# Side work of two batches laid out anew over the steps of a batched decoder layer; layer norms applied by ScalarE; GpSimd's adds in halves

### What does this kernel compute?

```python
def reference(x, ctx_512, ...):
    x = x + attn(layernorm(x), wq, wk, wv, wo)            # 16 heads of 16, causal, softmax over 256
    x = x + xattn(layernorm(x), ctx_512, ...)             # 16 heads against 1601 context rows of width 64, with rope
    x = x + ffn(layernorm(x), w_gate, w_up, w_down)       # 256 -> 1024 -> 256
    return x

def ffn(x, w_gate, w_up, w_down):                         # bitlinear: activations to 8 bits, weights to -1, 0, 1
    h = sigmoid(bitlinear(x, w_gate)) * bitlinear(x, w_up)
    return bitlinear(h, w_down)
```

### What was edited?

The side work is put on the steps by name and by engine (`A_PE`, `A_ACT`, ... and `D_PE`, `D_ACT`, ...) instead of by ticks common to all engines. The self-attention of batch b+1 begins at step 0 of batch b; a group of scores at step S has its exp at S+1, reciprocal and division at S+2, transpose at S+3. The feed-forward part of batch b-1 reaches from step 8 to step 50: its layer norm is at steps 9 to 13, its quantising at 20, its first transpose at 38. Eight masked query heads are written two a step, and the two instructions of the second quantising stand in different steps. ScalarE applies the layer norms (scale and bias, with the bias from two small GpSimd instructions a norm) instead of VectorE. GpSimd adds each `probs` buffer in two halves of 512 columns, each after its own exp. The inputs are loaded a batch earlier, the output of a batch is stored at the start of the batch after next. The two semaphores of each kind for `p_side` are counted over both kinds of work. The work ahead of the first batch and after the last one keeps its order.

```diff
--- before.py
+++ after.py
...
-A_TICKS = 22
-D_TICKS = 12
-
-D_AT = {8: (0,), 9: (1,), 10: (2,), 11: (3,), 12: (4,), 13: (5,), 14: (6,), 15: (7,), 16: (8,), 17: (9,), 19: (10, 11)}
...
-A_AT = {12: (0,), 13: (1,), 20: (2,), 21: (3,), 22: (4,), 23: (5,), 24: (6,), 25: (7,), 26: (8,), 27: (9,), 28: (10,), 29: (11,), 30: (12,), 31: (13,), 32: (14,), 33: (15,), 34: (16, 17), 35: (18,), 36: (19,), 37: (20,), 38: (21,)}
...
+HC_LINK = (15, 23)
+S_AT = (10, 12, 14, 16, 17, 19, 21, 22, 24, 26, 27, 29)
+T_LAG = 3
+
+
+def plan(**at):
+
+    steps = {}
+    for name, n in at.items():
+        steps.setdefault(n, []).append(name)
+    return steps
+
+
+A_PE = plan(x1T=2, kq=3, v=4, **{f"t{n}": S_AT[n] + T_LAG for n in range(GROUPS)}, **{f"pv{g}": S_AT[3 * g + 2] + T_LAG + 1 for g in range(4)},
+            **{f"s{n}": S_AT[n] for n in range(GROUPS)}, k0=33, k1=33, op=34, k2=35, k3=35, x2T=37)
+D_PE = plan(out0=8, out1=9, x3T=38, gu0=40, gu1=41, gu2=43, gu3=44, hT0=46, dn0=47, hT1=48, dn1=50)
+A_ACT = plan(x1=1, x1T=2, kq=3, v=4, qm0=4, qm1=5, qm2=6, qm3=7, **{f"e{n}": S_AT[n] + 1 for n in range(GROUPS)}, **{f"t{n}": S_AT[n] + T_LAG for n in range(GROUPS)},
+             **{f"pv{g}": S_AT[3 * g + 2] + T_LAG + 1 for g in range(4)}, k0=33, k1=33, k2=35, k3=35, x2=36, x2T=37)
+D_ACT = plan(x3=13, xq=35, x3T=38, g0=40, g1=41, g2=43, g3=44, hq0=45, hT0=46, hq1=47, hT1=48)
+A_DVE_FIRST = plan(**{f"r{n}": S_AT[n] + 2 for n in range(GROUPS)})
+A_DVE = plan(lna=0, **{f"m{n}": S_AT[n] for n in range(GROUPS)}, k0=33, k1=33, op=34, k2=35, k3=35)
+D_DVE = plan(out=9, lnf=14, xq=20, u0=40, u1=41, hs0=42, hm0=42, u2=43, hc0=44, u3=44, hs1=45, hm1=45, hc1=46, dn0=47, dn1=50)
+A_POOL = plan(lna=0, mask=8, **{f"n{n}": S_AT[n] + 2 for n in range(GROUPS)}, lnb=35)
+D_POOL = plan(lnf=10)
...
             def batch(b, bp):
-                if not last(b):
-                    load_x(b + 1, 1 - bp)
-                    load_kv(b + 1)
+                if b >= 2:
+                    store(b - 2)
                 for q in range(NQ):
                     if b or q:
                         inverses(*((b, q - 1) if q else (b - 1, NQ - 1)))
-                    if q == 1 and not first(b):
-                        store(b - 1)
+                    if q == 2 and b + 2 < NB:
+                        load_x(b + 2, bp)
+                        load_kv(b + 2)
                     if q < NQ - 1:
                         shift_row(b, q + 1)
                     elif not last(b):
                         shift_row(b + 1, 0)
 
             batches(sp, batch)
+            store(NB - 2)
...
                 pool.tensor_tensor(ln_rs[k][:, :], ln_ve[k][:, :], negp[:, :], ALU.pow).then_inc(ln_rstd[k], 1)
+                pool.wait_ge(ln_rstd[k], at(ln_rstd[k], b, 1))
+                for tt in range(TT):
+                    ins = pool.tensor_scalar(ln_nb[k][:, tt:tt + 1], ln_mv[k][:, tt, 0:1], ln_rs[k][:, tt:tt + 1], -1.0, ALU.mult, ALU.mult)
+                ins.then_inc(ln_bias[k], 1)
...
             def add(b, q, t):
 
+                a = acc[q % 2]
                 for s in range(2):
+                    cs = slice(s * QC, (s + 1) * QC)
                     pool.wait_ge(p_ready[s], at(p_ready[s], b, q * NK + t + 1))
-                a = acc[q % 2]
-                if t == 1:
-                    if b or q >= 2:
-                        sb_, sq = before(b, q, 2)
-                        pool.wait_ge(m_full[M_BANK["sum", sb_, sq]], M_NTH["sum", sb_, sq])
-                    pool.tensor_tensor(a[:, :], probs[:, slot(b, q, 0), :], probs[:, slot(b, q, 1), :], ALU.add).then_inc(add_pool, 1)
-                else:
-                    pool.wait_ge(add_pool, at(add_pool, b, q * N_POOL + t - 1))
-                    pool.tensor_tensor(a[:, :], a[:, :], probs[:, slot(b, q, t), :], ALU.add).then_inc(add_pool, 1)
-
-            def a_tick(b, bp, k):
-                if k == 0:
+                    if t == 1:
+                        if s == 0 and (b or q >= 2):
+                            sb_, sq = before(b, q, 2)
+                            pool.wait_ge(m_full[M_BANK["sum", sb_, sq]], M_NTH["sum", sb_, sq])
+                        pool.tensor_tensor(a[:, cs], probs[:, slot(b, q, 0), cs], probs[:, slot(b, q, 1), cs], ALU.add).then_inc(add_pool[s], 1)
+                    else:
+                        pool.wait_ge(add_pool[s], at(add_pool[s], b, q * N_POOL + t - 1))
+                        pool.tensor_tensor(a[:, cs], a[:, cs], probs[:, slot(b, q, t), cs], ALU.add).then_inc(add_pool[s], 1)
...
+            def norm_apply(b, k, src, dst):
+                act.wait_ge(ln_bias[k], at(ln_bias[k], b, 1))
+                for tt in range(TT):
+                    ins = act.activation(dst[:, tt, :], src[:, tt, :], ACT.Identity, scale=ln_rs[k][:, tt:tt + 1], bias=ln_nb[k][:, tt:tt + 1])
+                ins.then_inc(ln_done[k], 1)
...
+            def a_side(b, bp, name):
+                if name == "x1":
+
+                    act.wait_ge(side_full[A_BANK["x2T"]], a_at(b - 1, "x2T"))
+                    norm_apply(b, "a", x_in[bp], xn)
+                if name == "x2":
+                    act.wait_ge(side_full[A_BANK["x1T"]], a_at(b, "x1T"))
+                    norm_apply(b, "b", x1[bp], xn)
...
+                if name == "qm0":
+                    act.wait_ge(side_full[A_BANK["s11"]], a_at(b - 1, "s11"))
+                    act.wait_ge(side_full[D_BANK["dn1"]], d_at(b - 3, "dn1"))
+                if name[0:2] == "qm":
+                    h = 2 * int(name[2:])
+                    ins = q_heads(b, range(h, h + 2))
+                    if name == "qm3":
+                        ins.then_inc(side_out[A_BANK["qT"]], 1)
...
+                if name == "x3":
+                    act.wait_ge(out_stored, at(out_stored, b, 0))
+                    norm_apply(b, "f", x2, xn3)
...
-            def norm_apply(b, k, src, dst):
-                dve.wait_ge(ln_rstd[k], at(ln_rstd[k], b, 1))
-                for tt in range(TT):
-                    ins = dve.tensor_scalar(dst[:, tt, :], src[:, tt, :], ln_mv[k][:, tt, 0:1], ln_rs[k][:, tt:tt + 1],
-                                            ALU.subtract, ALU.mult)
-                ins.then_inc(ln_done[k], 1)
...
-                if k in (7, 9):
-                    tt = (k - 7) // 2
-                    link = 10 + 6 * tt
+                if name[0:2] == "hs":
...
-                    dve.tensor_tensor(col(12, tt), col(12, tt), col(6, tt), ALU.mult)
+                    dve.tensor_scalar(col(12, tt), col(12, tt), col(6, tt), None, ALU.mult).then_inc(f_chain, 1)
                     dve.tensor_scalar(col(14, tt), col(10, tt), wsc[:, 2:3], None, ALU.mult).then_inc(f_chain, 1)
-                    dve.wait_ge(f_chain, at(f_chain, b, link + 4))
-                    quantise(b, hb[tt][:, :], col(12, tt), link + 5).then_inc(f_hq, 1)
-                if k in (10, 11):
-                    tt = k - 10
-                    dve.wait_ge(d_full[D_BANK[f"dn{tt}"]], d_at(b, f"dn{tt}"))
+                if name[0:2] == "hm":
+                    tt = int(name[2:])
+                    dve.wait_ge(f_chain, at(f_chain, b, 9 + 8 * tt + 5))
+                    dve.tensor_scalar(hb[tt][:, :], hb[tt][:, :], col(12, tt), MAGIC, ALU.mult, ALU.add).then_inc(f_chain, 1)
+                if name[0:2] == "hc":
+                    tt = int(name[2:])
+                    dve.wait_ge(f_chain, at(f_chain, b, HC_LINK[tt]))
+                    dve.tensor_scalar(hb[tt][:, :], hb[tt][:, :], MAGIC - 128.0, MAGIC + 127.0, ALU.max, ALU.min).then_inc(f_hq, 1)
...
-            def a_tick(b, bp, k, d_before=None):
-                if k == 2:
-
-                    if d_before is not None:
-                        for bank in range(2):
-                            pe.wait_ge(d_out[bank], at(d_out[bank], d_before, D_PER[bank]))
-                    pe.wait_ge(a_out[A_BANK["x1T"]], a_at(b, "x1T") - 1)
+                ins.then_inc(side_full[A_BANK[f"pv{g}"]], 1)
+
+            def a_side(b, bp, name):
+                if name == "x1T":
+                    pe.wait_ge(side_out[A_BANK["x1T"]], a_at(b, "x1T") - 1)
...
-                for k in D_AT.get(n, ()) if not first(b) else ():
-                    d_tick(b - 1, 1 - bp, k)
-                for k in A_AT.get(n, ()) if not last(b) else ():
-                    a_tick(b + 1, 1 - bp, k, d_before=None if first(b) else b - 1)
+                for name in D_PE.get(n, ()) if not first(b) else ():
+                    d_side(b - 1, 1 - bp, name)
+                for name in A_PE.get(n, ()) if not last(b) else ():
+                    a_side(b + 1, 1 - bp, name)
...
```

More of the change, by code:

```diff
@@ L106 @@
 N_DVE = NK - 1 - N_POOL
-A_USES = [("x1T", 0), ("kT", 1), ("qT", 0), ("v", 1)]
-for _n in range(12):
-    A_USES.append((f"s{_n}", 0))
+GROUPS = 12
+A_BANK = {"x1T": 0, "kT": 1, "qT": 0, "v": 1, "op": 0, "x2T": 1, "k0": 0, "k1": 1, "k2": 0, "k3": 1}
+A_BANK |= {f"s{n}": 0 for n in range(GROUPS)} | {f"t{n}": 1 for n in range(GROUPS)} | {f"pv{g}": 1 for g in range(4)}
```

(205 more changed lines are left out.)

348 lines of the change are left out of this document (157 added, 191 removed).

### Where does the old version spend its time?

How to read it: one execution, slowest core, us unless ns; L and a number is a source line. 1 busy time by engine, 2 the same in 40 slices (tenths; PEclk the granted TensorE clock), 3 DMA queues, 4 the chain that set the end, 5 groups by cost and what they waited for, 6 DMA issues and landing times.

```text
span 1901.2 us, 23262 instructions
## 1 busy us (share of the span) xinstructions
PE 1649.8 (87%) x7930; PEld 1011.8 (53%) x7930; DVE 1010.7 (53%) x1935; ACT 863.2 (45%) x1946; POOL 996.6 (52%) x603
## 2 busy tenths in 40 slices
PE   6898888987899789988889788997889888898994
PEld 3555555555556356555555555654655555564532
DVE  4216645565455734656456644557446664566623
ACT  2543354434544454435545345444545345443441
POOL 2113754664556455564647556564555645573660
PEclk8997999999999899999999999998999999998997
DMA  7200000000000000000001000000000000000000
GB/s 178 77 22 15 6 1 7 21 6 12 7 4 24 1 12 7 20 7 12 1 6 25 2 12 7 7 21 12 1 6 21 6 12 1 7 12 1 18 7 11
DMA packets 59472, 30.11 MB, mean 16 GB/s; under 512 B 39644, under 2 KB 55004, under 8 KB 59356
## 3 DMA queue, kind: packets, MB, share of 16 engines
q1 hardware_dynamic: 59356, 28.63, 5.7%
HBM read 26.12 MB, written 2.23 MB: 15 GB/s over the span
## 4 chain that ended last, share of the span: by engine, by line
PE 62%; DVE 12%; issue 9%; POOL 8%; ACT 7%; DMA 1%; SPq 0%; POOLq 0%; ACTq 0%; DVEq 0%
PE p_pv L1321 17%; PE p_mx L1294 8%; PE p_sc L1311 8%; PE p_sc L1312 7%; POOL acc L577 4%; PE p_side L1129 4%; PE p_mx L1283 4%; DVE pmax L1005 3%; PE p_side L1138 3%; PE p_side L1235 3%; ACT ps L684 2%; POOL ps L547 2%; DVE xn L864 2%; ACT probs L767 2%; PE p_mx L1330 1%
## 5 line engine op out<-in xcount | busy, mean ns | idle before, releaser
L1005 DVE TENSOR_REDUCE pmax<-p_mx 128x1 f32<-128x402 f32 x1024 | 530.7, 567 | 383.0 <-PE p_mx L1294 377.8
L577 POOL TENSOR_TENSOR acc<-acc,probs 128x1024 f32<-128x1024 f32 x256 | 610.2, 2383 | 195.9 <-ACT probs L767 181.3
L767 ACT ACTIVATE probs<-p_sc 128x512 f32<-128x512 f32 (+1 forms) x832 | 469.8, 600 | 488.8 <-PE p_sc L1312 484.1
L1321 PE MATMUL p_pv<-probs,kv 128*64 128x512 f32 (+1 forms) x1664 | 394.5, 612 | 0.0
L1311 PE MATMUL p_sc<-Q,K 128*128 128x512 f32 (+1 forms) x832 | 371.4, 446 | 8.7 <-ACT probs L767 7.0
L1294 PE MATMUL p_mx<-K,Q 128*128 128x402 f32 x1024 | 336.6, 378 | 42.3 <-DVE pmax L1005 38.9
L1312 PE MATMUL p_sc<-Q,K 128*128 128x512 f32 (+1 forms) x832 | 335.8, 404 | 0.0
L1294 PEld LDWEIGHTS p_mx<-K,Q 128*128 128x128 f32 x1024 | 188.8, 194 | 217.3 <-issue 103.6
L1321 PEld LDWEIGHTS p_pv<-probs,kv 128*64 128x64 f32 (+1 forms) x1664 | 110.3, 139 | 215.0 <-issue 189.5
L547 POOL TENSOR_TENSOR ps<-ps,s_inv 128x512 f32<-128x512 f32 x96 | 119.6, 1246 | 199.4 <-DVE s_inv L913 199.4
L1311 PEld LDWEIGHTS p_sc<-Q,K 128*128 128x128 f32 (+1 forms) x832 | 158.3, 190 | 63.6 <-ACT probs L767 26.5
(11 more groups left out here) (202 smaller groups left out, 1688.5 us busy)
## 6 DMA issues: line engine op xcount, KB each, us to landing
sums<-r_dram SPq DMA_DIRECT2D x64, 128.0 KB, 2.9
kv_in<-in_ctx_dram SPq DMA_DIRECT2D x8, 384.0 KB
x_in<-in_x_dram SPq DMA_DIRECT2D x8, 256.0 KB, 3.0
out_dram<-xn SPq DMA_DIRECT2D x8, 256.0 KB, 2.2
qm<-in_L_ffn_w_gate_dram SPq DMA_DIRECT2D x2, 512.0 KB, 4.5
probs<-in_L_xattn_Wq_dram SPq DMA_DIRECT2D x8, 128.0 KB, 2.2
probs<-in_L_xattn_Wo_dram SPq DMA_DIRECT2D x8, 128.0 KB, 2.4
ctxT<-in_L_xattn_Wq_dram SPq DMA_DIRECT2D x8, 128.0 KB, 2.2
```

Of the source, the lines that this page charges most:

```text
L577: pool.tensor_tensor(a[:, :], a[:, :], probs[:, slot(b, q, t), :], ALU.add).then_inc(add_pool, 1)
L767: act.activation(probs[0:m, slot(b, q, t), s * QC:(s + 1) * QC], p_sc[0:m, s, :], ACT.Exp).then_inc(p_ready[s], 1)
L1005: dve.tensor_reduce(pmax[q % 2][:, c // 4, c % 4:c % 4 + 1], m_bank("mx", b, q, c)[:, 0:CH], AX.X, ALU.max).then_inc(m_out[M_BANK["mx", b, ...
L1321: ins = pe.matmul(p_pv[s * DC:(s + 1) * DC, :], kv[bp][0:m, t, 0:DC], probs[0:m, slot(b, q, t), s * QC:(s + 1) * QC], start=t == 0, stop=t ...
```

### How long did it take before?

| what | before |
|---|---|
| time, median of 3 | 1904.84 us (1902.53 to 1906.98) |
| the profiled execution | 1902.94 us, span 1901.2 us |
| PE busy | 1649.8 us (87%) |
| DVE busy | 1010.7 us (53%) |
| POOL busy | 996.6 us (52%) |
| ACT busy | 863.2 us (45%) |
| chain that ended last, by engine | PE 62%, DVE 12%, issue 9%, POOL 8%, ACT 7% |

### What happened to the run time?

Run time went down by 8.0%.

The new kernel took 1750.11 us (median of 4, 1748.32 to 1753.81) against 1903.68 us before: a ratio of 0.9202, 95% interval 0.9168 to 0.9235, or 153.6 us less.

What follows compares the result with a forecast made beforehand. TensorE, running main and side matmuls in one order, was taken to set the pace: 1904.84 - 71 (chain waits) - 17 (row maxima) - 24 (clock) + 7 (new hops) = 1800 us, 8 in 10 between 1755 and 1850.

Steps and rivals of the forecast that it cites:

- the list of waits that would go: TensorE's waits for divided probabilities 36.7 us, the feed-forward's first transpose 35.7, self-attention scores' exp 16.4; row maxima 33.8 beside them.
- Waits that chains of two to three steps take away: TensorE's three large side-chain waits, 88.8 us over about seven batches: 80% taken as gone, 71 us.
- Row maxima: TensorE's 33.8 us wait for row maxima, partly behind VectorE's place in a side chain: half taken as gone, 17 us.
- Clock: TensorE's matmuls near long waits, run at a lowered clock: up to 47 us in seven batches, 24 us counted.
- New hops of one step: Keys' transpose behind the fourth attention copy, scores behind the previous step's exp: an estimated 7 us taken back.
- the fourth attention copy: Copy one step ahead of the keys' transpose; this new hop was part of the 7 us taken back.
- neither is the bound: Layer norms move from VectorE to ScalarE; neither engine was taken as the bound, and no time was counted.
- The strongest rival: Waits only change names, GpSimd's 31 us come on the path through the probabilities' ring: 1936 us; slower had chance 0.06.
- 31 were estimated: GpSimd's adds in halves: 0.11 us more on each of 288 adds, 31 us, with room for it on GpSimd.

### Why the time fell by more than was predicted

The main cause was named rightly and is shown. TensorE runs main and side matmuls in one order, and in the kernel before most links of the side chains (scores, exp, division, transpose, and the like) had one step or less, so that TensorE stood still for them. The change spreads each chain over two to three steps or more. With the new places alone, the norms back on VectorE and the adds whole, the kernel took 1771 us against 1900; the whole change took 1750 against 1904. With the self-attention chain drawn back to one step and all else new, it took 1846 us, and TensorE waited 83.8 us for the divided probabilities, for which it does not wait at all in the new kernel's steady part.

The prediction added up to 1800 us, the kernel took 1750 us. The step that failed is the list of waits that would go: the prediction counted the three largest and put seven smaller ones of the same cause, 42.2 us in all, at nothing without a reason. Second, it took 24 us off TensorE's busy time, which fell by 43.1 us. Against these stands an error the other way, which hid part of the miss: row maxima were to cost 17 us less and cost 9 us more. Term by term, by the two traces:

- *Waits that chains of two to three steps take away: 71 us of 88.8.* The prediction took 80% of three waits: for the divided probabilities (36.7 us), for the feed-forward's first transpose (35.7 us) and of self-attention scores for the exp (16.4 us). The first two are gone; the third, for which the new places were feared to make a wait of their own, is still 13.8 us. That is 75 us, so the step was right in its sum.
- *Smaller waits of the same kind: left out.* Seven more waits of TensorE, five for ScalarE and two for VectorE, each at most 0.3 to 1.2 us long, 42.2 us in all, stood in the same list; all are gone. With the new places alone only 3.3 us of them were left, so they had the same cause. This was the largest term missed on the side of the gain: beside the 88.8 us that were counted they are not a remainder.
- *Row maxima: 17 us less.* They cost 9 us more, 43.1 for 33.8. The prediction took it that VectorE's long chains would no longer stand ahead of the maxima. They stand there in another form: the row scale of the feed-forward's input, a 128x2 instruction that took 0.17 us before, takes 3.84 us in its new place, where GpSimd adds, and TensorE waits 4.0 us for the maxima behind it, once in each of six batches. With the row scale alone moved eleven steps on, to where GpSimd has no adds, it took 0.17 us again, the wait fell to 13.3 us and the kernel took 1725 us. So the new layout gives away 25 us there.
- *Clock: 24 us of at most 47.* TensorE's busy time fell by 43.1 us with the same matmuls; the mean granted clock was 0.950 over the span of 1901.2 us before and 0.964 over 1751.8 us after. As an estimate from these, 0.050 x 1901.2 - 0.036 x 1751.8 = 32 us of full clock more. So the clock accounts for about 32 of the 43 us, two thirds of the 47 that the prediction took for the most. Of the other 11 us about 3 are records of 14 matmuls that the new trace lacks, and the rest stays open. Slow matmuls stand right behind long waits, seen in this stretch of the kernel before (start us, us, what, then in brackets the idle time ahead and what ended it):

```profile
1022.65 1.89 PE L1283 MATMUL p_mx<-x2T,M 128*128 128x256 f32 x8
...
1069.76 0.58 PE L1245 MATMUL p_side<-identb,pT 128*128 128x128 bf16 x4 [5.27 <-ACT pT L707]
1070.14 3.72 PE L1283 MATMUL p_mx<-x2T,M 128*128 128x256 f32 x8
```

  The same eight matmuls take 1.89 us in one place and 3.72 us behind an idle time of 5.27 us, where the granted clock was 0.50, the lower of its two levels, 1.2 instead of 2.4 GHz. With the short self-attention chain the mean clock was 0.946 over 1841.9 us, by the same sum 36 us of full clock less than in the new kernel, and busy time went back up by 34.6 us. Halving the gain of the clock was thus too little by some 8 us; for the other 11 us the prediction had no term.
- *New hops of one step: 7 us back.* The wait for the fourth attention copy that the prediction feared ahead of the keys' transpose does not appear; of the small waits only those for the exp of the main scores grew, from 5.2 to 9.1 us.

Together: -75.0 - 42.2 + 9.3 - 43.1 = -151 us, with +3.9 for the exp and -2.6 for the maxima's transpose -149.7, against 149.4 between the spans. Two terms too small (42 and 19 us) less one of the wrong sign (26 us) make 35 of the 50 us by which the forecast was high. Smaller differences of 4, 3 and 3 us make 10 more, and the last 5 us are no effect: the two profiled executions lie 149.4 us apart, the times in the sum 154.7.

The other two parts of the change are small beside the places, though the move of the norms is worth more than was thought when the prediction said of VectorE and ScalarE that neither is the bound. With the norms put back on VectorE alone the kernel took 1780 us, 29 more: there an instruction of 0.41 us stands for 4.4 us in most batches while GpSimd adds, and TensorE's wait for row maxima is 59.9 us instead of 43.1. With the adds made whole alone it took 1757 us, 7 more, within what the intervals leave open. The earlier loads, the later store and the split pieces were not undone in any run; in the list of TensorE's waits before, only 1.3 us are for a transfer. The strongest rival, that the waits would only change their names and GpSimd's extra time would come on the path, for 1936 us, did not come: GpSimd's busy time grew by 58 us, from 996.6 to 1055.0, of which the halves are 40.7 us where 31 were estimated, and TensorE waits for it nowhere in the steady part. The place of the feed-forward's input chain paid nothing on balance: with layer norm, row scale and quantising drawn together just ahead of its transpose, 24.3 us of waits came back, but the row scale was out of the adds, and the kernel took 1738 us, 12 less, though the intervals overlap a little.

### What carries over to other kernels?

Where one engine runs main and side work in one order, count how many links of a side chain fall within one step: here each was a wait of 0.3 to 5 us, most of them in every batch, and the small ones of one cause added up to half as much as the large (42.2 and 88.8 us). Put a step or more between links, and add the clock's price to the waits: here 106 us less idle time came with 43 us less busy time, about 32 of them by the granted clock. In placing VectorE's pieces, look at what GpSimd does in that step: a tiny instruction put among its adds cost this kernel 25 us.

### What did the hardware show that I had not expected?

A VectorE instruction on two columns can stand for 3.8 us. In this stretch of the new kernel (start us, us, engine, line; first VectorE, then GpSimd) the reduction of 1009.44 runs at its usual 0.68 us beside GpSimd's adds, and the row scale of 1010.15 ends at 1013.98, just as GpSimd's fourth half add ends, at 1013.96:

```profile
1009.44 0.68 DVE L1014 TENSOR_REDUCE f_s<-xn 128x2 f32<-128x512 f32 x1
1010.15 3.83 DVE L1016 TENSOR_SCALAR f_s<-f_s 128x2 f32<-128x2 f32 x1
1014.02 0.17 DVE L1018 RECIPROCAL f_s<-f_s 128x2 f32<-128x2 f32 x1
```

```profile
1009.00 2.51 POOL L636 TENSOR_TENSOR acc<-probs 128x512 f32<-128x512 f32 x2
1011.48 2.48 POOL L639 TENSOR_TENSOR acc<-acc,probs 128x512 f32<-128x512 f32 x2
```

TensorE's next row maximum came after an idle time of 3.98 us:

```profile
1015.97 0.70 PE L1362 MATMUL p_mx<-K,Q 128*128 128x402 f32 x1 [3.98 <-DVE pmax L1081]
```

The Trainium skill's page "SBUF — State Buffer", section "Who interferes with whom", says that VectorE and GpSimd share a pair of ports under an exclusive lock, that tensor_scalar can contend for it, in the modes that use both ports, that tensor_reduce on this chip never does, and that whichever issues first holds the pair for its whole instruction while the other is blocked. The trace agrees on which of the two was held (3.83 us for the row scale, 0.68 us for the reduction) and goes beyond it in one point: the hold lasted through the three half adds that followed the one running, 3 x 1.25 us, and not only to the end of the one running. Shorter GpSimd instructions were therefore no remedy. With whole adds and all else new, the same chain of VectorE took 1.27 and 2.28 us in two places in place of 0.17 and 0.23, about as much: one instruction ended with the running add, the next was held by the add after it. A norm of 0.41 us on VectorE stood for 4.4 us beside half adds and for 1.8 us beside whole ones.
